# Vision tower on eight cores: expert up projections packed into full rows, fillers, fills and value copies placed anew

## The edit

It repacks the up projections of m1 and m3. The normalized row is transposed into xm: channels 0 to 127 fill 128 partitions of its first half; channels 128 to 191 stand twice in its second half, on partitions 0 to 63 and 64 to 127. The weights are laid out alike: 128 rows of the first product, 128 rows of the second, and a third block with the 64 remaining rows of both, one above the other. So a product is one matmul over 128 rows and one over 64, and the 64-row matmuls of the two products alternate between the upper and the lower half of the partitions. Both products of an expert are now complete only at the end of its up projection. The number of matmuls stays. The big weight buffer shrinks, and the waits of the soft experts' weight loads on m1's down projections shift with it.

It also moves GpSimd fills: a1's behind the RWKV numerator, a2's and a3's behind the normalization that runs at the same time. It copies a1's values out before the first exponential instead of after it, and changes the numbers of fillers.

```diff
-M1_W = 2816
-BIG_W = 8 * M1_W
+M1_W = 2304
+BIG_W = 20480
-    "start": 8, "tokenizer": (3, 3, 3, 2, 3, 1),
-    "norm": (14, 7, 7, 7, 9, 7, 9, 7), "turned": (1, 1, 2, 2, 2, 2, 2, 2),
+    "start": 8, "haar": 6, "tokenizer": (3, 3, 3, 2, 3, 1),
+    "norm": (19, 7, 7, 8, 11, 7, 9, 8), "turned": (1, 1, 2, 3, 2, 2, 2, 2),
-    ... "scores": {"a1": 0, "a2": 0, "a3": 1}, "softmax": {"a1": 2, "a2": 4, "a3": 5},
+    ... "scores": {"a1": (0, 0, 0, 0), "a2": (0, 0, 0, 0), "a3": (0, 3, 0, 1)}, "softmax": {"a1": 4, "a2": 4, "a3": 5},
...
+            stay_warm(pe, WARM["haar"], 4)
...
+                if n not in PACKED:
+                    cols = slice(half * DH, half * DH + DH)
+                    out, x = xn[:, cols], h[:, cols]
+                elif half == 0:
+                    out, x = xn[:, 0:128], h[:, 0:128]
+                else:
+                    out = xn[:, 128:256].rearrange("p (a n) -> p a n", a=2)
+                    x = h[:, 128:D].unsqueeze(1).to_broadcast([128, 2, 64])
+                v.tensor_scalar(out, x, mv[:, 0:1], rstd[:, :], ALU.subtract, ALU.mult).then_inc(S["ln_xn"], 1)
...
+        PACKED = (3, 7)
...
+                    m = pe.transpose(ps[:, 6 + half, 0:NX], xn[:, 128 * half:128 * half + 128], ident[:, :])
...
+            if c.tag == "a1":
+                values()
             for i, u0 in enumerate(range(0, c.units, c.fill)):
                 act.wait_ge(c.sems["arg"], i + 1)
                 x = c.p[:, u0:u0 + c.fill, :, 0:T].rearrange("p u s t -> p (u s) t")
                 act.activation(x, x, ACT.Exp, scale=c.scale).then_inc(c.sems["exp"], 1)
-                if c.tag == "a1" and i == 0:
-                    values()
...
+                x = tok(xm[:, 0, :])[:, :, 0:T]
                 for w in range(2):
                     for m4 in range(nc_):
-                        for k in range(2):
-                            m = pe.matmul(ps[0:rows_, 2 * (e % 2) + w, NT * m4:NT * m4 + NT],
-                                          up[:, w, k, rows_ * m4:rows_ * m4 + rows_], tok(xt[:, k, :])[:, :, 0:T],
-                                          start=k == 0, stop=k == 1)
-                    m.then_inc(c.sems["hid_mm"], 1)
+                        pe.matmul(ps[0:rows_, 2 * (e % 2) + w, NT * m4:NT * m4 + NT],
+                                  up[:, w, rows_ * m4:rows_ * m4 + rows_], x, start=m4 == 0, stop=False)
+                for m4 in range(nc_):
+                    for w in range(2):
+                        at = slice(64 * w, 64 * w + 64)
+                        m = pe.matmul(ps[0:rows_, 2 * (e % 2) + w, NT * m4:NT * m4 + NT],
+                                      up[at, 2, rows_ * m4:rows_ * m4 + rows_], tok(xm[at, 1, :])[:, :, 0:T],
+                                      start=False, stop=m4 == nc_ - 1)
+                        if m4 == nc_ - 1:
+                            m.then_inc(c.sems["hid_mm"], 1)
...
-            pool.wait_ge(S["f3_mm"], 1)
+            rwkv_numerator(pool)
             pool.memset(att1.v_all, 0.0)
             pool.memset(att1.p_all, 0.0).then_inc(att1.sems["zeroed"], 1)
-            rwkv_numerator(pool)
             pool.wait_ge(S["resid"], att1.n + 1)
+            pool.wait_ge(S["ln_xn"], 2 * 3 + 2)
             pool.memset(att2.p_all, 0.0).then_inc(att2.sems["zeroed"], 1)
...
             pool.wait_ge(S["resid"], SOFT + 1)
+            pool.wait_ge(S["ln_xn"], 2 * 6 + 2)
             pool.memset(att3.v_all, 0.0)
...
     def pairs(w1, w2):
-        return np.stack([experts(w1, DH), experts(w2, DH)], 2)
+        return np.stack([w1[:, :128], w2[:, :128], np.concatenate([w1[:, 128:], w2[:, 128:]], 1)], 2)
```

More of the change, by code:

```diff
@@ L57 @@
 SPLIT_W = 4992
-M1_W = 2816
-BIG_W = 8 * M1_W
+M1_W = 2304
+BIG_W = 20480
 WARM = {
-    "start": 8, "tokenizer": (3, 3, 3, 2, 3, 1),
-    "norm": (14, 7, 7, 7, 9, 7, 9, 7), "turned": (1, 1, 2, 2, 2, 2, 2, 2),
+    "start": 8, "haar": 6, "tokenizer": (3, 3, 3, 2, 3, 1),
+    "norm": (19, 7, 7, 8, 11, 7, 9, 8), "turned": (1, 1, 2, 3, 2, 2, 2, 2),
     "rwkv": 20,
-    "copies": {"a1": 3, "a2": 3, "a3": 5}, "scores": {"a1": 0, "a2": 0, "a3": 1}, "softmax": {"a1": 2, "a2": 4, "a3": 5},
+    "copies": {"a1": 3, "a2": 3, "a3": 5}, "scores": {"a1": (0, 0, 0, 0), "a2": (0, 0, 0, 0), "a3": (0, 3, 0, 1)}, "softmax": {"a1": 4, "a2": 4, "a3": 5},
     "turn": {"a2": 3, "a3": 3}, "weigh": {"a1": 0, "a2": 0, "a3": 2},
@@ L115, in vit_tower @@
         h = sb("h", 128, D)
-        xn = sb("xn", 128, D)
+        xn = sb("xn", 128, 256)
         XT = NX + 4
@@ L127, in vit_tower @@
         inb = sb("inb", 128, 6)
-        wrouter = sb("wrouter", DH, 2, 17)
+        wrouter = sb("wrouter", 128, 2, 17)
         cmask = sb("cmask", 128, T)
@@ L140, in vit_tower @@
         xt = xt_store[0:DH, :, 1:1 + NX]
+        xm = sb("xm", 128, 2, NX)
         xt97 = xt_store[:, :, 1:1 + NX]
@@ L465, in tokenizer_dve @@
             v.wait_ge(S["ln_stat"], 1)
-            link(v.scalar_tensor_tensor(xn[:, :], h[:, :], mv[:, 0:1], ln_scale[:, :], ALU.subtract, ALU.mult))
+            link(v.scalar_tensor_tensor(xn[:, 0:D], h[:, :], mv[:, 0:1], ln_scale[:, :], ALU.subtract, ALU.mult))
             v.wait_ge(S["ln_std"], 1)
             link(v.reciprocal(rstd[:, :], std[:, :]))
-            link(v.scalar_tensor_tensor(h[:, :], xn[:, :], rstd[:, :], ln_shift[:, :], ALU.mult, ALU.add))
+            link(v.scalar_tensor_tensor(h[:, :], xn[:, 0:D], rstd[:, :], ln_shift[:, :], ALU.mult, ALU.add))
         def statistics_dve(v, x):
@@ L492, in normalize_dve @@
             for half in range(2):
-                cols = slice(half * DH, half * DH + DH)
-                v.tensor_scalar(xn[:, cols], h[:, cols], mv[:, 0:1], rstd[:, :], ALU.subtract, ALU.mult)\
-                    .then_inc(S["ln_xn"], 1)
+                if n not in PACKED:
[7 more added lines that the diff above has]
+                v.tensor_scalar(out, x, mv[:, 0:1], rstd[:, :], ALU.subtract, ALU.mult).then_inc(S["ln_xn"], 1)
         def normalize_act(act, n, then):
@@ L502, in normalize_act @@
                 act.wait_ge(S["ln_tp"], 2 * n + 1)
-                act.activation(xt[:, 0, :], ps[0:DH, 6, 0:NX], ACT.Copy).then_inc(S["ln_xt"], 1)
+                if n in PACKED:
+                    act.activation(xm[:, 0, :], ps[:, 6, 0:NX], ACT.Copy).then_inc(S["ln_xt"], 1)
+                else:
+                    act.activation(xt[:, 0, :], ps[0:DH, 6, 0:NX], ACT.Copy).then_inc(S["ln_xt"], 1)
                 load_table(act, then)
@@ L511, in layernorm_dve @@
             v.wait_ge(S["ln_tp"], 2 * n + 2)
-            v.tensor_copy(xt[:, 1, :], ps[0:DH, 7, 0:NX]).then_inc(S["ln_xt"], 1)
+            if n in PACKED:
+                v.tensor_copy(xm[:, 1, :], ps[:, 7, 0:NX]).then_inc(S["ln_xt"], 1)
+            else:
+                v.tensor_copy(xt[:, 1, :], ps[0:DH, 7, 0:NX]).then_inc(S["ln_xt"], 1)
             xt_ready(v, n)
@@ L518, in layernorm_pe @@
                 pe.wait_ge(S["ln_xn"], 2 * n + 1 + half)
-                pe.transpose(ps[0:DH, 6 + half, 0:NX], xn[:, half * DH:half * DH + DH], ident[:, :])\
-                    .then_inc(S["ln_tp"], 1)
+                if n not in PACKED:
+                    m = pe.transpose(ps[0:DH, 6 + half, 0:NX], xn[:, half * DH:half * DH + DH], ident[:, :])
+                else:
+                    m = pe.transpose(ps[:, 6 + half, 0:NX], xn[:, 128 * half:128 * half + 128], ident[:, :])
+                m.then_inc(S["ln_tp"], 1)
             if n < 2:
@@ L761, in attn_pe @@
                 m.then_inc(c.sems["s_mm"], 1)
-                stay_warm(pe, WARM["scores"][c.tag], 3)
+                stay_warm(pe, WARM["scores"][c.tag][g], 3)
             for par in range(2):
@@ L1034, in __init__ @@
                 self.n, self.tag, self.col0, self.nr = n, tag, col0, nr
-                size = 4 * rows_ * nc_ + nc_ * D
-                self.routed = [(rows_, nc_, cut(big_w, base + size * e, 2, 2, rows_ * nc_, rows=DH),
-                                cut(big_w, base + size * e + 4 * rows_ * nc_, nc_, D, rows=rows_), e) for e in range(8)]
+                size = 3 * rows_ * nc_ + nc_ * D
+                self.routed = [(rows_, nc_, cut(big_w, base + size * e, 3, rows_ * nc_),
+                                cut(big_w, base + size * e + 3 * rows_ * nc_, nc_, D, rows=rows_), e) for e in range(8)]
                 self.experts = self.routed
                 if shared:
-                    up = cut(attn_w, SHARED_W, 2, 2, 768, rows=DH)
-                    down = cut(attn_w, SHARED_W + 4 * 768, 6, D)
-                    self.experts = [(128, 3, up[:, :, :, 384 * i:384 * i + 384], down[:, 3 * i:3 * i + 3, :], 8)
+                    up = cut(attn_w, SHARED_W, 3, 768)
+                    down = cut(attn_w, SHARED_W + 3 * 768, 6, D)
+                    self.experts = [(128, 3, up[:, :, 384 * i:384 * i + 384], down[:, 3 * i:3 * i + 3, :], 8)
                                     for i in range(2)] + self.routed
@@ L1057, in vit_tower @@
         SHARED_W = 2304
```

(10 more changed lines are left out.)

## What the kernel has to compute

```python
h = h + L1_ffn(layernorm(h))      # "m1": 8 experts, hidden 512
h = h + L3_ffn(layernorm(h))      # "m3": 8 experts, hidden 192, and a shared one, hidden 768
# m1, for every expert e (top 1):
oe = silu(xe @ w1[e]) * (xe @ w2[e]) @ w3[e]          # w1, w2: [192, 512]
# m3, for every expert e (top 2), and the shared expert:
g = silu(x @ w_gate[e]); u = x @ w_up[e]              # [192, 192]
expert_out = (g * u) @ w_down[e]
shared = silu(x @ ws_gate) * (x @ ws_up) @ ws_down    # [192, 768]
```

## Baseline

| what | value |
|---|---|
| time, median of 3 runs | 263.5 us (262.53 to 264.04) |
| profiled execution, its own time | 264.3 us |
| its span (slowest core, core 7) | 262.4 us |
| spans of the other seven cores | 251.5 to 255.1 us |
| granted clock, core 7 / other cores | 0.952 / 0.976 to 0.992 |
| TensorE busy | 241.4 us, 92% |
| VectorE, ScalarE, GpSimd busy | 122.8, 99.3, 57.1 us |
| m1 up projections of experts 0 and 1 (core 7, from 86.11 us) | 13.01 us for 64 records |
| ScalarE in a1: first exponential, value copies, second exponential start at | 70.02, 70.81, 72.15 us |
| GpSimd fills of a1's buffers | 31.86 to 35.82 us |

### Its profile

One profiled execution on the slowest core, in us unless ns is written; L12 is line 12 of the kernel. 1 busy time (PEld: TensorE's weight loads), 2 busy tenths in 40 slices (PEclk: granted clock), 3 DMA queues, 4 the chain that ended last, 5 costly groups with the idle time before them and its releaser, 6 DMA issues.

```text
span 262.4 us, 4608 instructions; the slowest of 8 cores (251.5 to 262.4 us)
## 1 busy us (share of the span) xinstructions
PE 241.4 (92%) x1849; PEld 193.4 (74%) x1849; DVE 122.8 (47%) x339; ACT 99.3 (38%) x195; POOL 57.1 (22%) x76
## 2 busy tenths in 40 slices
PE   7899969799788999999989999799999899999994
PEld 3877547478576999999958656587868557759994
DVE  3848748621965311212243437978262352444632
ACT  4532335263375400010331655695173312464112
POOL 6996942000003000086000001651000010000000
PEclk9999979999979658999999999999999999799998
DMA  6999999999700924679279249100000000000000
GB/s 156 245 254 245 245 237 235 237 242 243 197 0 2 273 88 111 191 194 265 87 192 275 78 115 248 44 2 0 2 0 1 1 0 2 2 0 0 2 0 12
DMA packets 9189, 31.01 MB, mean 118 GB/s; under 512 B 1760, under 2 KB 3084, under 8 KB 8208
## 3 DMA queue, kind: packets, MB, share of 16 engines
q1 hardware_dynamic: 9024, 30.13, 45.2%
q10 hardware_dynamic: 144, 0.59, 0.9%
HBM read 30.64 MB, written 0.08 MB: 117 GB/s over the span
## 4 chain that ended last, share of the span: by engine, by line
PE 71%; DVE 17%; ACT 4%; DMA 3%; issue 3%; SPq 1%; DVEq 0%; ACTq 0%
PE ps L1080 19%; PE ps L1094 7%; PE ps L741 5%; PE ps L182 5%; PE ps L1303 4%; PE ps L1323 3%; DMA early<-in_pl_w 3%; PE ps L541 2%; PE ps L1292 2%; DVE xn L494 2%; DVE early L400 2%; PE ps L1293 2%; PE ps L766 2%; PE ps L519 2%; PE ps L777 1%
## 5 line engine op out<-in xcount | busy, mean ns | idle before, releaser
L182 PE MATMUL ps<-idle 128*128 128x512 bf16 x173 | 47.0, 399 | 1.3 <-POOL idle L1613 1.3
L1080 PE MATMUL ps<-xt_store,big_w 96*128 96x102 f32 (+1 forms) x384 | 47.9, 288 | 0.0
L1080 PEld LDWEIGHTS ps<-xt_store,big_w 96*128 96x128 f32 (+1 forms) x384 | 47.6, 203 | 0.0
L182 PEld LDWEIGHTS ps<-idle 128*128 128x128 bf16 x173 | 17.6, 104 | 16.1 <-issue 2.9
L177 ACT ACT_TABLE_LOAD x21 | 26.9, 1283 | 1.1 <-PEq L1827 0.7
L1107 ACT ACTIVATE early<-ps 128x408 f32<-128x408 f32 (+2 forms) x18 | 7.6, 422 | 51.2 <-PE ps L1080 51.1
L1166 DVE TENSOR_TENSOR ht<-early,ps 128x408 f32<-128x408 f32 (+2 forms) x18 | 8.5, 471 | 37.0 <-PE ps L1080 37.0
L1383 POOL CAST soft_w_high<-big_w 97x1536 fp32r<-97x1536 f32 x4 | 5.9, 1463 | 71.7 <-PE ps L1281 45.1
L1094 PE MATMUL ps<-big_w,ht 128*128 128x192 f32 (+1 forms) x96 | 19.1, 340 | 0.0
L1094 PEld LDWEIGHTS ps<-big_w,ht 128*128 128x128 f32 (+1 forms) x96 | 16.1, 199 | 0.1
L382 POOL TENSOR_SCALAR early<-ident,vec 96x96 f32<-96x96 f32 x27 | 14.3, 544 | 1.8 <-DMA ident<-in_ident 1.8
(11 more groups left out here) (244 smaller groups left out, 415.0 us busy)
## 6 DMA issues: line engine op xcount, KB each, us to landing
big_w<-in_m_up SPq DMA_DIRECT2D x8, 768.0 KB, 30.6
big_w<-in_soft_w SPq DMA_DIRECT2D x8, 576.0 KB
big_w<-in_m_down SPq DMA_DIRECT2D x8, 384.0 KB, 30.3
big_w<-in_m_up SPq DMA_DIRECT2D x8, 288.0 KB, 6.1
attn_w<-in_a_k SPq DMA_DIRECT2D x2, 576.0 KB, 12.2
big_w<-in_m_down SPq DMA_DIRECT2D x8, 144.0 KB, 7.6
attn_w<-in_m_shared_up SPq DMA_DIRECT2D x1, 1152.0 KB, 9.2
rows<-in_rows SPq DMA_DIRECT2D x1, 872.5 KB
```

The costliest lines, as they stand in the source:

```text
L182: pe.matmul(ps[:, bank, :], idle[:, 0:128], idle, start=True, stop=True)
L1080: m = pe.matmul(ps[0:rows_, 2 * (e % 2) + w, NT * m4:NT * m4 + NT], up[:, w, k, rows_ * m4:rows_ * m4 + rows_], tok(xt[:, k, :])[:, :, 0:T ...
```

## On the chip

The edit saved 5.6% of the run time.

| what | before | after |
|---|---|---|
| time, median | 263.77 us (4 runs, 262.53 to 264.69) | 249.24 us (4 runs, 248.10 to 250.02) |
| ratio after / before, 95% interval | | 0.9435 [0.9382, 0.9487] |
| spans of the eight cores | 251.5 to 262.4 us | 243.4 to 247.4 us |
| granted clock, lowest and highest core | 0.952, 0.992 | 0.976, 1.000 |

The changed kernel is 14.5 us faster. Where a whole die runs at a lower clock in some executions of a kernel and the time is longer, ratios and the times given beside the experiments leave those executions out.

A forecast was written before the change was run, and what follows sets the result against it. The prediction took TensorE to bound the kernel; packing, fills and copies summed to 13.5 us, giving 250 us with the clock as it is, and about a microsecond of clock made it 249 us, between 243 and 257.

The forecast's parts named there:

- TensorE sets the end in the expert layers: Both expert layers: TensorE, busy for 92% of the span, bounds the kernel through an unbroken run of up and down projections.
- two 64-row matmuls on opposite halves of the array run at once at full output width: Up projections of m1 and m3: neighbouring 64-row pairs overlap, 60 ns each for 128 weight columns and 45 ns for 96.
- packing saves 10.5 us: Up projections: eight m1 experts save 6.8 us, routed m3 experts 2.8 us, shared ones 1.3 us, less 0.4 us for silu.
- the last expert's silu comes later, for 0.4 us: End of the expert layer: the last expert's silu is released later, giving back some 0.4 us of the saving.
- moving the fills saves 2.1 us: Normalizing pairs at the first and fourth norm, slowed while GpSimd fills: moving the fills saves 1.4 and 0.7 us.
- copying the values first saves 0.9 us: a1: copies ahead of the exponentials bring the second exponential on the chain forward by about 0.9 us.
- clock is worth about a microsecond: Slowest core, at half clock from 92 to 99 us: fillers in existing waits may soften this by a microsecond on average.
- The one more stretch at half clock that the prediction feared: Slower case: pairs do not overlap and a core meets another 13 us half-clock stretch, costing 6.5 us; near 267 us, slower 0.03.

## Looking back

### Why the sum held though three of its terms were off

The kernel went from 263.77 to 249.24 us. The largest part is TensorE's clock: on the slowest core the expert layer m1 became 10.9 us shorter, and 6.5 us of that is a stretch at half clock in its opening, which the changed kernel no longer has. That came with the fillers, fills and copies together: put on the kernel before without the packing, they took it from 263.4 to 254.31 us. The packed up projections are worth 4.5 us alone and 5.1 us on top of the rest. Taken back one at a time, the fillers are worth 3.6 us and the moved fills, behind which VectorE no longer stands still, 2.4 us; for the copies no gain is shown. The prediction said 249 us, but by another split: two large misses cancelled, and that the total came out right is luck.

- **That TensorE sets the end in the expert layers** held: its up and down projections follow each other without a gap in the chain of both kernels.
- **That two 64-row matmuls on opposite halves of the array run at once at full output width** held. With the 64-row group issued a second time right behind itself, the second group took 0.89 us for 16 records in m1, 56 ns each, where 60 was forecast, and 0.36 us for 8 in m3, 45 ns, as forecast; 128-row records took 110 and 87.5 ns. The Trainium skill says the same in "TensorEngine Tiling (Array Packing)", section Tiling Modes: different tiles can load weights and multiply in parallel.
- **That packing saves 10.5 us** failed, and this is the step that went wrong: the term was mis-sized. It left out what changing between the two forms costs. The same 64-row group costs 1.07 us when a 128-row group stands ahead of it, 0.18 us more than behind another 64-row group; the down projection behind it takes 1.50 us instead of 1.32 in m1 and 0.85 instead of 0.67 in m3. In m3 the group costs 0.52 us, 0.16 us more than behind its own kind. That is some 0.35 us for each of 18 experts (the shared one counts as two), 6.3 us in all. In m3 the way in and out eats the whole saving of a routed expert (up and down projection 2.07 us before and after); in m1 0.54 of the 0.85 us forecast is left for each. Packing alone took the kernel from 263.4 to 258.89 us, a gain of 4.5 us, and taking it away from the changed kernel cost 5.1 us. The Trainium skill has this as a rule: "Changing tiling mode (not just tile) drains the TensorE" ("TensorEngine Tiling (Array Packing)", section Tiling Modes, under Key Properties). The traces agree: each change costs 0.16 to 0.18 us here.
- **That the last expert's silu comes later, for 0.4 us** held: from the last up projection's end to the last sum it took 244.03 - 242.21 = 1.82 us, against 259.13 - 257.72 = 1.41 us before; 0.18 us of it is the way out of the 64-row form.
- **That moving the fills saves 2.1 us** held: with the fills put back the kernel took 251.66 us, 2.4 us more, and VectorE's first normalizing pair took 3.57 us instead of 0.65 and ended 0.12 us behind a fill of 2.65 us on GpSimd. The Trainium skill gives a mechanism in "SBUF — State Buffer", section Who interferes with whom: a VectorE instruction in a mode that uses two ports, which a tensor_scalar like the normalization can enter, shares a pair of ports with GpSimd, and the later of the two waits for the other's whole instruction. The trace shows the wait and its end; the mode and the port no run here shows.
- **That copying the values first saves 0.9 us** held along the chain of one core (23.56 us for a1 against 24.51 us with the copies put back) and is not borne out for the time: with the copies put back the kernel took 248.26 us, no slower than 249.24 us, though not measured beside it. The step was forecast for the chain of one core; over eight cores a1 took 23.6 to 26.7 us with the copies ahead and 24.5 to 25.4 us with them put back, as some cores had more half-clock time with the copies ahead.
- **That clock is worth about a microsecond** failed: it is worth several times that, and no row gave the figure. The one more stretch at half clock that the prediction feared did not come, and the one in m1's opening went. Of the six runs of the kernel before that the experiments are compared with, five have a core at a clock of 0.961 or less; in the four runs of the changed kernel the lowest is 0.975. With the old fillers alone the changed kernel took 252.80 us; most of that loss lies from a2 to m3's router, 102.7 us instead of 100.4 on the slowest cores, which are at half clock for a while in a3. With old fillers, fills and copies together it took 258.89 us: 9.65 us over the changed kernel, where the three put back one at a time cost 3.6, 2.4 and -1.0 us, 5.0 together. The other 4.7 us, an estimate from runs on more than one chip, fit the stretch at half clock in m1's opening. It is in the trace of that kernel (on its slowest two cores; m1 takes 41.95 us there instead of 35.35) and of the kernel before (core 7, 13.01 us instead of 7.22 for the same work), and in none of the traces with only one of the three put back. Which pair of them brings it back was not tried, and why it hits one core and not another is open.

### What to carry to other kernels

Packing two half-height matmuls into the array pays only where the packed group is long against the two changes of form around it: here 16 records with 128 columns paid, 8 records with 96 columns just broke even. So price the change of form first, and put packed groups next to each other where the order allows. And where the time is that of the slowest of eight cores, read the clock row of every core: parts that each cost little alone can together leave one core at half clock for many microseconds, and single undo runs then do not add up to the whole.

### What the runs showed of the hardware

Going from 128-row to 64-row matmuls, or back, cost 0.16 to 0.18 us at full clock, with weights of 96 and of 128 columns alike (the 64-row group 0.52 instead of 0.36 us and 1.07 instead of 0.89 us, the down projection behind it 0.85 instead of 0.67 us and 1.50 instead of 1.32 us). Between 64-row groups nothing was lost: 16 records took 0.89 us, half of the 1.76 us of 16 records of 128 rows.

Before, the up projections' records of 128-column weights came every 111 ns (3.55 us for 32) and of 96-column weights every 87.5 ns (1.40 us for 16), at 102 moving columns each. So the weights' columns count there, as the moving columns are the same; the rows do not, as with 128 rows instead of 96 the first still took 110 ns. The Trainium skill ("TensorE: Matmul & The Clock Gate", section LDWEIGHTS) lets a weight load take its columns divided by 1.2, in ns, whatever the rows; by that an estimate is 107 ns for 128 columns and 80 ns for 96. The first figure fits and the second is short by 7.5 ns; that the loads are what binds m1's up projections is likely, but no run here separates it.

The new weight layout loads faster: the eight 768 KB blocks of m1's up weights took 30.6 us from issue to landing (median) as 96 rows and 20.4 us as 128. With packing alone it was 19.2 us, without packing 29.6 us, so it comes from the layout. No instruction of TensorE waited for these loads in either trace, so they do not explain the time.
